# A filter table built on GpSimd and a new order of weight preparation, ahead of a convolution with linear attention

## What was changed

The filter table's steps go from VectorE to GpSimd, but for the maxima, the scale and the reciprocal, which VectorE takes after the folding. GpSimd's memsets of `t_hi` and `t_lo` stand before the table's first steps and before its last ones. ScalarE issues the fetch of the attention weights after the two activations on `bn_v`, and squares the convolution's weights ahead of the attention's.

```diff
-TAB_STEPS = 9
+TAB_STEPS = 5
 # GpSimd, behind pair_off
+            nc.gpsimd.memset(t_hi[:, :, HB * STRIP:], 0.0).then_inc(zeroed, 1)
+            pool.wait_ge(taps_in, 16)
+            nc.gpsimd.tensor_tensor(dwt[:, :], taps_raw[:, 0:KS * KS], taps_raw[:, KS * KS:], ALU.add).then_inc(tab_step, 1)
+            pool.wait_ge(tab_step, 1)
+            nc.gpsimd.tensor_scalar(dwa[:, :], dwt[:, :], -1.0, None, ALU.mult).then_inc(tab_step, 1)
             nc.gpsimd.memset(win_f[:, :, 0:HALO, :], 0.0).then_inc(borders, 1)
...
+            nc.gpsimd.memset(t_lo[:, :, HB * STRIP:], 0.0).then_inc(zeroed, 1)
+            pool.wait_ge(early, 1)
+            pool.wait_ge(tab_scale, 4)
+            nc.gpsimd.tensor_scalar(tab_rows, dwt[0:C].rearrange("p (a b) -> p b a", a=KS), tmp[0:C, 0:1], None, ALU.mult).then_inc(tab_step, 1)
+            pool.wait_ge(tab_step, 3)
+            nc.gpsimd.tensor_copy(tab16[:, :, 0], tab[:, :]).then_inc(tab_step, 1)
+            pool.wait_ge(tab_step, 4)
+            nc.gpsimd.tensor_tensor(tab16[:, :, 1], tab[:, :], tab16[:, :, 0], ALU.subtract).then_inc(tab_step, 1)
             nc.gpsimd.memset(eps6[:, :], ATT_EPS).then_inc(early, 1)
...
             within(head_mask[:, :], DH, 1).then_inc(masks, 1)
-            for tile in (t_hi, t_lo):
-                nc.gpsimd.memset(tile[:, :, HB * STRIP:], 0.0).then_inc(zeroed, 1)
 # ScalarE
             act.dma_start(conv_raw[:, :], conv_in).then_inc(conv_w_in, 16)
-            act.dma_start(att_raw[:, :], att_in).then_inc(att_w_in, 16)
...
             nc.scalar.activation(rsq[:, :], rsq[:, :], ACT.Exp, scale=-0.5).then_inc(set_log, 1)
+            act.dma_start(att_raw[:, :], att_in).then_inc(att_w_in, 16)
+            act.wait_ge(w3_ready, 1)
+            nc.scalar.activation(sqs[:, :, :], w3f, ACT.Square).then_inc(squared, 1)
             act.wait_ge(att_w_in, 16)
...
-            act.wait_ge(w3_ready, 1)
-            nc.scalar.activation(sqs[:, :, :], w3f, ACT.Square).then_inc(squared, 1)
 # VectorE
-            dve.wait_ge(taps_in, 16)
-            dve.wait_ge(early, 1)
-            then(tab_step, nc.vector.tensor_tensor(dwt[:, :], taps_raw[:, 0:KS * KS], taps_raw[:, KS * KS:], ALU.add))
...
             nc.vector.tensor_tensor(mid, mid, w1f, ALU.add).then_inc(w3_ready, 1)
+            dve.wait_ge(tab_step, 2)
+            nc.vector.reduce_max(tmp[:, 3:4], dwt[:, :], AX.X).then_inc(tab_scale, 1)
+            nc.vector.reduce_max(tmp[:, 4:5], dwa[:, :], AX.X).then_inc(tab_scale, 1)
+            dve.wait_ge(tab_scale, 2)
+            then(tab_scale, nc.vector.tensor_scalar(dw_scale[:, :], tmp[:, 3:4], tmp[:, 4:5], 1e-30, ALU.max, ALU.max))
+            then(tab_scale, nc.vector.reciprocal(tmp[:, 0:1], dw_scale[:, :]))
...
-            dve.wait_ge(squared, 3)
+            dve.wait_ge(squared, 1)
             nc.vector.reduce_sum(sq_c[:, :], sqs[:, :, :].rearrange("p t n -> p n t"), AX.X).then_inc(weights, 1)
             group_variance(x_stat, gm_ps, gd_done)
+            dve.wait_ge(squared, 3)
             nc.vector.reduce_sum(sq_l[:, 0:3], sq_att[:, 0:3, :], AX.X).then_inc(weights, 1)
```

More of the change, by code:

```diff
@@ L234, in conv_and_linear_attention @@
         w3_ready, w3_scaled, w3_high = sem("w3_ready"), sem("w3_scaled"), sem("w3_high")
-        tab_step, table_out = sem("tab_step"), sem("table_out")
+        tab_step, tab_scale, table_out = sem("tab_step"), sem("tab_scale"), sem("table_out")
         band_in = [sem(f"band_in{g}") for g in range(C // GRP)]
@@ L434, in _ @@
                 nc.gpsimd.memset(tile[:, 1:PW - 1, 0::PW - 1], 0.0).then_inc(borders, 1)
+            nc.gpsimd.memset(t_lo[:, :, HB * STRIP:], 0.0).then_inc(zeroed, 1)
+            first = (BLK - 1) * PITCH + ROWS
+            tab_rows = tab[:, first:first + KS * PITCH].rearrange("p (b f) -> p b f", f=PITCH)[:, :, 0:KS]
+            pool.wait_ge(early, 1)
[5 more added lines that the diff above has]
+            nc.gpsimd.tensor_tensor(tab16[:, :, 1], tab[:, :], tab16[:, :, 0], ALU.subtract).then_inc(tab_step, 1)
             nc.gpsimd.memset(eps6[:, :], ATT_EPS).then_inc(early, 1)
@@ L1018, in _ @@
             nc.vector.tensor_tensor(mid, mid, w1f, ALU.add).then_inc(w3_ready, 1)
+            dve.wait_ge(tab_step, 2)
+            nc.vector.reduce_max(tmp[:, 3:4], dwt[:, :], AX.X).then_inc(tab_scale, 1)
+            nc.vector.reduce_max(tmp[:, 4:5], dwa[:, :], AX.X).then_inc(tab_scale, 1)
+            dve.wait_ge(tab_scale, 2)
+            steps["tab_scale"] = 2
+            then(tab_scale, nc.vector.tensor_scalar(dw_scale[:, :], tmp[:, 3:4], tmp[:, 4:5], 1e-30, ALU.max, ALU.max))
+            then(tab_scale, nc.vector.reciprocal(tmp[:, 0:1], dw_scale[:, :]))
             for i, (first_chunk, last_chunk) in enumerate(X_IN):
@@ L1073, in message_weights_set @@
             def message_weights_set():
-                dve.wait_ge(zeroed, 2)
+                dve.wait_ge(zeroed, 4)
                 for s, h in enumerate(halves):
```

## The program it belongs to

```python
# x: (16, 64, 56, 56) f32
def conv_block(x):                       # L0
    rep = silu(bn(conv3x3(x, w3), 1) + bn(conv1x1(x, w1), 2))
    y = rep + depthwise7x7(x, dw7) + depthwise7x7(x, dwk)
    return silu(bn(y, 3))
def attention_block(x):                  # L1, tokens = pixels, 8 heads of 8
    q, k, v = xs @ Wq, xs @ Wk, xs @ Wv
    Q, K = elu(q) + 1, elu(k) + 1        # linear attention
    msg = layer_norm((Q @ (K.T @ v)) / (Q @ K.sum()) @ Wm) * ln1_g + ln1_b
    h1 = relu(concat(xs, msg) @ W1)
    return xs + layer_norm(h1 @ W2) * ln2_g + ln2_b
x = x + conv_block(group_norm(x))        # 32 groups
x = x + attention_block(group_norm(x))
```

## Baseline

| what | us |
|---|---|
| time before, median of 2 runs (152.02 to 152.7) | 152.36 |
| the profiled execution's own time | 151.42 |
| its span on the slowest core (core 4; the 8 cores: 134.1 to 149.7) | 149.7 |
| TensorE matmuls busy | 133.8 (89%) |
| VectorE busy | 99.7 (67%) |
| ScalarE busy | 94.1 (63%) |
| GpSimd busy | 64.1 (43%) |

### Profiler output for the unedited kernel

One profiled execution on the slowest core, in us unless ns is written; L12 is line 12 of the kernel. 1 busy time (PEld: TensorE's weight loads), 2 busy tenths in 40 slices (PEclk: granted clock), 3 DMA queues, 4 the chain that ended last, 5 costly groups with the idle time before them and its releaser, 6 DMA issues.

```text
span 149.7 us, 3830 instructions; the slowest of 8 cores (134.1 to 149.7 us)
## 1 busy us (share of the span) xinstructions
PE 133.8 (89%) x1459; PEld 83.4 (56%) x1459; DVE 99.7 (67%) x238; ACT 94.1 (63%) x199; POOL 64.1 (43%) x95
## 2 busy tenths in 40 slices
PE   0897889999999999999968879999999999999930
PEld 0674666685999978568855666744332423242300
DVE  0399999979596466948756999873433361766650
ACT  3122199674435347747649979778888887667650
POOL 7996059623030000296009992025458706293000
PEclk9999999988888888888888888888888888888885
DMA  3991699998059600000000000000000010222224
GB/s 91 226 309 61 139 174 159 175 184 154 11 112 207 117 7 0 4 0 4 0 0 0 4 7 0 0 4 2 0 0 0 4 31 0 60 63 61 61 66 92
DMA packets 12401, 9.69 MB, mean 65 GB/s; under 512 B 800, under 2 KB 11744, under 8 KB 12384
## 3 DMA queue, kind: packets, MB, share of 16 engines
q1 hardware_dynamic: 12096, 8.62, 28.5%
q10 hardware_dynamic: 288, 0.83, 2.0%
HBM read 7.76 MB, written 1.69 MB: 63 GB/s over the span
## 4 chain that ended last, share of the span: by engine, by line
PE 73%; DVE 12%; ACT 6%; DMA 3%; issue 2%; DVEq 0%
PE bank L1538 14%; PE bank L1567 11%; PE bank L1807 5%; PE bank L1769 5%; PE bank L1758 5%; PE bank L1815 5%; PE bank L1519 4%; PE bank L1784 4%; PE bank L1492 4%; DMA taps_raw<-taps 3%; PE bank L1793 3%; PE bank L1680 3%; DVE bn L990 2%; PE bank L1692 2%; PE bank L1551 2%
## 5 line engine op out<-in xcount | busy, mean ns | idle before, releaser
L1492 PE MATMUL bank<-ones 128*128 128x256 f16 x126 | 19.4, 319 | 5.3 <-POOL pair_off L426 4.3
L1492 PEld LDWEIGHTS bank<-ones 128*128 128x128 f16 x126 | 13.7, 116 | 9.8 <-POOL pair_off L426 4.3
L1567 PE MATMUL bank<-arena,t_hi 112*128 112x128 f16 x128 | 16.9, 237 | 0.0
L1567 PE MATMUL bank<-arena,t_lo 112*128 112x128 f16 x128 | 16.9, 237 | 0.0
L1538 PE MATMUL bank<-pad_hi,conv_w 64*64 64x448 f16 (+1 forms) x288 | 15.9, 360 | 0.0
L535 POOL TENSOR_TENSOR y_all<-y_all,arena 128x448 f32<-128x448 f32 (+1 forms) x8 | 8.1, 1016 | 15.7 <-ACT arena L789 15.7
L475 POOL TENSOR_TENSOR pad_lo<-win_f,pad_hi 128x448 f16<-128x448 f32 x7 | 10.1, 1463 | 10.3 <-ACT pad_hi L643 10.3
L668 ACT ACTIVATE y_low<-bank 98x256 f32<-98x256 f32 x16 | 6.1, 383 | 12.2 <-PE bank L1567 12.2
L1567 PEld LDWEIGHTS bank<-arena,t_hi 112*128 112x128 f16 x128 | 13.6, 106 | 0.4 <-issue 0.4
L1567 PEld LDWEIGHTS bank<-arena,t_lo 112*128 112x128 f16 x128 | 13.6, 106 | 0.0
L1538 PEld LDWEIGHTS bank<-pad_hi,conv_w 64*64 64x64 f16 x288 | 8.5, 116 | 5.2 <-issue 1.1
(11 more groups left out here) (224 smaller groups left out, 337.5 us busy)
## 6 DMA issues: line engine op xcount, KB each, us to landing
arena<-table SPq DMA_DIRECT2D x16, 224.0 KB
xbuf<-x SPq DMA_DIRECT2D x4, 392.0 KB, 7.0
xbuf<-x SPq DMA_DIRECT2D x3, 448.0 KB, 9.5
out<-xbuf SPq DMA_DIRECT2D x12, 112.0 KB, 2.3
conv_raw<-conv_in ACTq DMA_DIRECT2D x1, 456.0 KB, 5.8
att_raw<-att_in ACTq DMA_DIRECT2D x1, 352.0 KB, 8.8
xbuf<-x SPq DMA_DIRECT2D x1, 224.0 KB, 9.7
out<-xbuf SPq DMA_DIRECT2D x4, 56.0 KB, 2.0
```

What stands on the lines that cost most here:

```text
L1492: nc.tensor.matmul(bank[at][:, 0:2 * P], idle[:, 0:P], idle, start=True, stop=True)
L1567: mm = nc.tensor.matmul(dst, tile[:, c, s * STRIP:s * STRIP + M], taps, start=(s == 0 and half == 0), stop=(s == 1 and half == 1))
```

## Timing with the edit

Faster: a run takes 9.2% less time than it did.

The changed kernel takes 138.6 us (median of 11; 137.19 to 150.71) against 152.18 us (median of 10; 151.59 to 152.7): a ratio of 0.9081, 95% interval 0.9041 to 0.9122. The prediction was 151.1 us.

What follows compares the result with a forecast made beforehand. The prediction took TensorE as the bound, with a VectorE chain deciding when its real work begins. Statistics 0.7 us earlier plus weights 0.5 us sooner gave about 1.2 us off 152.36: 151.1 us, range 149.4 to 152.4.

Steps and rivals of the forecast that it cites:

- the 1.2 us: The summed gain ahead of TensorE's real work: statistics 0.7 us earlier plus weights 0.5 us sooner, of 152.36 us.
- the prediction's first sentence: It said the profiled core is bound by TensorE once the pixels are normalised, with a VectorE chain deciding the start.
- GpSimd's late scaling of the weights: Rival: GpSimd's table steps and masks delay weight scaling and first convolution by 2 us, about 154 us; no separate chance given.
- The folding starts 1.5 us earlier: Folding of the batch norms on VectorE, begun at 8.95 us, could start near 7.4 with the table on GpSimd.
- the statistics some 0.7 us earlier: Statistics of x, at 11.58 us before, start about 0.7 us earlier, after the folding and four small instructions.
- The four small instructions: Two maxima, a scale and a reciprocal put between folding and statistics, estimated at 0.8 us.
- The convolution's weights land 0.5 us sooner without the attention's beside them: The folding's input should land somewhat sooner, as attention weights no longer share the engines; 0.5 us allowed.
- The rest is hidden: GpSimd's five table steps fit its 7.07 us idle time, later bands arrive in time, attention squares fall in a ScalarE wait.
- The table left: The filter table was forecast to leave some 4 us later than before the change.
- both halves are still there in time: Band loads, moved by 3 to 4 us, still precede the depthwise product's needs: first half at 37.6 us, second some 8 later.

## Looking back

### Why the prediction was wrong

**The main cause of the 13.6 us was in none of its terms.** In the kernel before, two neighbouring cores ran at a granted clock of 0.81 from about 28 us to the end and took 149.2 and 149.7 us of span, where the other six took 134.1 to 137.3 us; in eleven of twelve executions of the changed kernel no pair did. In a later measurement of both beside each other, on one chip, the kernel before was at 152 us in 29 of 29 executions, always with such a pair, and the changed kernel at 139 us in six of seven. The clock is thus the shown cause of the measured outcome, and on such a chip the fall of the clock goes with the kernel. On two other chips the kernel before had such a pair in one of 7 and in none of 23 executions, and took 139 to 140 us itself.

**The step that failed** is the base of the sum: the 1.2 us were taken off 152.36 us, the time of a core at 0.81 of the clock, as if that clock would stay. That this core is bound by TensorE, the prediction's first sentence, is right; why TensorE was slower there than elsewhere was not asked, and a change of the clock was put at nothing without a reason. It was worth some 13 us. The list of cores stood in the profile: six cores 12 to 16 us shorter than the one whose rows carried the sum. The one rival that was priced, GpSimd's late scaling of the weights, did not come: it started at 17.82 us on core 4, before at 20.56.

**The folding starts 1.5 us earlier**, so the statistics some 0.7 us earlier: right. The folding came 1.2 us earlier, on average, on the cores where the convolution's weights land late, and 2.1 us on those where they land early; the statistics 0.7 us (11.5 to 10.9 us) and 1.5 us (10.3 to 8.8 us). Core 5, which had early weights and began its statistics at 11.6 us before, is left out of this. The four small instructions took the 0.8 us that were estimated.

**The convolution's weights land 0.5 us sooner without the attention's beside them**: no. The first activation on them starts at 5.70 us before and 5.76 us after, as a mean of the eight cores.

**The rest is hidden**: partly. GpSimd had 1.90 us to spare before it scaled the weights, and its five table steps took 1.4 times VectorE's time on core 4. The table left 3.1 us later on core 4 (12.0 against 8.95 us) and 3.8 to 4.7 us later on the others, as forecast; but its way to DRAM took 2.1 instead of 4.2 us on core 4, and the bands began only 1.0 us later there, 1.4 to 2.8 us on the others. That both halves are still there in time failed: TensorE had come forward as well, and the depthwise product paused, 1.1 us on one core for the bands themselves, 0.7 us on three and 1.5 us on another with no releaser in the profile; in one execution of 142.09 us a core waited 4.9 us for the bands. With the bands loaded earlier, from another table, no core paused there and the kernel took 137.8 instead of 138.57 us, with intervals that overlap.

**The sum of 1.2 us** against what the change is worth with no pair at the low clock: a ratio of 0.9952 (0.9916 to 0.9989), some 0.7 us of 139.28. The 0.5 us of the weights' landing did not come; that the 0.7 us left equal the measured gain is in part luck, as the cores gained 0.7 or 1.5 us ahead of the statistics and some lost up to 1.5 us in the depthwise product. How these add up on the slowest core of an execution is not shown.

**What in the change spares the pairs stays open.** The earlier start of the statistics alone is not borne out: with the nine table steps done once more by VectorE, so that six of the eight cores of its profile began their statistics at 14.4 to 14.5 us, and every other part changed, none of six executions had a pair at the low clock, on a chip where the kernel before had one in 9 of 11. But on another chip that same kernel had one in two of four, and its TensorE idles for 3.6 to 5.0 us ahead of the statistics, where the two kernels compared have 2.2 us at most, so it does not settle this. Nor is it enough that the two cores of a pair start their statistics together: five pairs did so within 0.51 us, in two other variants, and kept the full clock. The later bands, GpSimd's order and the later fetch were tried apart only on a chip where the kernel before itself hardly showed the level, so those runs say nothing of it.

### What to carry to other kernels

Before a change is summed on the slowest core, compare that core's granted clock and span with the others': where two cores stand 12 us or more apart at 0.81 of the clock, a change that moves the front stage by a microsecond or two may go with their return to the full clock, as it did here on some chips, and the range has to hold both outcomes. Judge the change itself by the cores or executions at the full clock (here 0.5%), and measure both kernels beside each other on more than one chip. A table that is moved off a busy engine also moves the transfers that hang on it; see what they run beside at their new time.

### What the hardware showed that was not expected

The level is 0.81 of the full 2.4 GHz, neither full nor half, and it takes both cores of a pair at nearly the same time, counted from each core's own start: between 28.5 and 29.0 us on cores 4 and 5, and in another profile between 28.5 and 29.0 us on cores 0 and 1 and between 27.75 and 28.25 us on cores 6 and 7, when TensorE had been busy for 7.6 to 8.0 of the 8 us from 20 to 28 us. Cores of either kernel that kept the full clock had been as busy, 7.6 to 8.0 us too. The Trainium skill, "TensorE: Matmul & The Clock Gate", Part 1, tells of a peak-current limiter that takes a whole die to 13/16 of the clock and holds it while the load lasts. The level agrees (0.81), and so does the holding (to the end of the span); that it takes the die does not: of the same die core 6 kept 1.00 to 100 us and core 7 to 74 us, then fell to half clock for some 5 us and came back, and they finished in 134.5 and 136.3 us.

One core of each pair gets the convolution's weights late: its first activation on them starts at 6.6 to 7.1 us, the other's at 4.6 to 4.7 us, in the kernel before as in the changed one (6.7 to 7.0 and 4.6 to 4.8 us). The Trainium skill, "HBM Reference", Specifications, says that the two cores of a domain share its bandwidth. That this is why the two differ by some 2 us no run here shows.
